# Gated cross-attention block, one core: two transpose steps of the attention exchanged with value products on TensorE

## The edit

On TensorE, turn_attention(2) moves ahead of attend(1, 1), and turn_attention(3) moves behind attend(2, 0). No instruction is added, removed or altered, and the programs of the other engines stay as they are.

```diff
             turn_attention(1)
             attend(0, 1)
             attend(1, 0)
+            turn_attention(2)
             attend(1, 1)
-            turn_attention(2)
+            attend(2, 0)
             turn_attention(3)
-            attend(2, 0)
             attend(2, 1)
             turn_x2(0)
             attend(3, 0)
```

## The computation

```python
# x (4, 256, 256), ctx (4, 256, 128), all float32; Wq, Wk (128, 128)
def _xattn(x_n, ctx):
    query = einsum('bnc,dc->bnd', ctx, Wq) + bq
    key = einsum('bnc,dc->bnd', ctx, Wk) + bk
    attention = softmax(einsum('bnd,bmd->bnm', query, key), axis=-1)
    return einsum('bln,bmn->blm', x_n, attention)

def _ffn(x_n):                      # operands of the products rounded to e4m3
    return qdot(gelu(qdot(x_n, w_gating[0])) * qdot(x_n, w_gating[1]), w_linear)   # 256 -> 1024 -> 256

x = x + tanh(g_xattn[0]) * _xattn(layernorm(x), ctx)
x = x + tanh(g_ffn[0]) * _ffn(layernorm(x))
```

## Where the time went without the edit

| | |
|---|---|
| median of 3 executions | 49.45 us (48.54 to 49.92) |
| profiled execution: time, span | 48.54 us, 46.5 us |
| granted TensorE clock, mean | 0.990 |
| PE busy | 41.4 us (89% of the span) |
| DVE (VectorE) busy | 35.7 us (77%) |
| ACT (ScalarE) busy | 27.3 us (59%) |
| POOL (GpSimd) busy | 19.8 us (43%) |
| share of the chain that ended last | PE 60%, DVE 21%, DMA 6% |

### Its profile

One profiled execution on the slowest core, in us unless ns is written; L12 is line 12 of the kernel. 1 busy time (PEld: TensorE's weight loads), 2 busy tenths in 40 slices (PEclk: granted clock), 3 DMA queues, 4 the chain that ended last, 5 costly groups with the idle time before them and its releaser, 6 DMA issues.

```text
span 46.5 us, 859 instructions
## 1 busy us (share of the span) xinstructions
PE 41.4 (89%) x245; PEld 28.4 (61%) x245; DVE 35.7 (77%) x123; ACT 27.3 (59%) x61; POOL 19.8 (43%) x40
## 2 busy tenths in 40 slices
PE   0999999999999989999999999999999999999000
PEld 0317887787878678874435675456566885885000
DVE  2101589999999999999999999189665999599700
ACT  3701446999666099753663899984569657364000
POOL 3200069981195864889107549600004990003200
PEclk9999999999999999999999999999999999999996
DMA  0599999999999996000000000000000065100092
GB/s 0 71 297 212 323 386 361 391 346 110 103 107 95 83 105 65 14 0 0 0 0 0 0 0 0 0 0 0 0 0 0 15 218 184 46 10 0 0 353 99
DMA packets 3460, 4.64 MB, mean 100 GB/s; under 512 B 384, under 2 KB 2048, under 8 KB 3456
## 3 DMA queue, kind: packets, MB, share of 16 engines
q1 hardware_dynamic: 2592, 3.80, 24.6%
q0 software_dynamic: 864, 0.79, 18.7%
HBM read 5.90 MB, written 1.05 MB: 149 GB/s over the span
## 4 chain that ended last, share of the span: by engine, by line
PE 60%; DVE 21%; DMA 6%; POOL 2%; ACT 2%; issue 1%; DVEq 1%
PE bank L667 14%; PE bank L656 14%; PE bank L679 13%; PE bank L626 8%; DMA par<-params_ctxT 6%; DVE nmax L436 5%; DVE st L412 4%; PE bank L589 4%; DVE attn L445 2%; PE bank L641 2%; DVE yo L494 2%; POOL attn L263 2%; PE bank L600 2%; PE bank L582 2%; DVE x L451 2%; PE bank L607 1%
## 5 line engine op out<-in xcount | busy, mean ns | idle before, releaser
L479 DVE SCALAR_TENSOR_TENSOR ap<-bank,gl 128x512 f16<-128x512 f32 (+1 forms) x20 | 11.6, 580 | 3.2 <-PE bank L667 1.9
L356 ACT ACTIVATE gl<-bank 128x512 bf16<-128x512 f32 (+1 forms) x20 | 10.1, 509 | 5.4 <-PE bank L656 5.2
L667 PE MATMUL bank<-xq,wg 128*128 128x512 fp8e4 (+1 forms) x40 | 10.2, 337 | 0.1
L656 PE MATMUL bank<-xq,wg 128*128 128x512 fp8e4 (+1 forms) x40 | 10.2, 336 | 0.0
L679 PE MATMUL bank<-wl,aq 128*128 128x256 fp8e4 x64 | 9.6, 273 | 0.0
L626 PE MATMUL bank<-attnT,xT_sb 128*128 128x256 f32 x32 | 8.0, 389 | 0.0
L679 PEld LDWEIGHTS bank<-wl,aq 128*128 128x128 f16 x64 | 6.1, 98 | 2.7 <-DVE aq L488 0.2
L626 PEld LDWEIGHTS bank<-attnT,xT_sb 128*128 128x128 f32 x32 | 5.6, 190 | 1.0 <-ACT attnT L336 0.4
L488 DVE TENSOR_SCALAR aq<-ap 128x512 uint16<-128x512 uint16 (+1 forms) x20 | 5.6, 285 | 0.0
L667 PEld LDWEIGHTS bank<-xq,wg 128*128 128x128 fp8e4 x40 | 3.5, 97 | 3.4 <-DVE ap L479 1.6
L276 POOL TENSOR_TENSOR yo<-ys,res 128x256 f32<-128x256 f32 x4 | 2.9, 748 | 5.7 <-ACT ys L364 5.7
(11 more groups left out here) (50 smaller groups left out, 57.3 us busy)
## 6 DMA issues: line engine op xcount, KB each, us to landing
x_sb<-x SPq DMA_DIRECT2D x4, 256.0 KB, 4.8
xT_sb<-xT SPq DMA_DIRECT2D x4, 256.0 KB, 5.1
out<-yo SPq DMA_DIRECT2D x6, 128.0 KB, 2.0
wg<-w_gating POOLq DMA_DIRECT2D x4, 128.0 KB, 6.9
par<-params_ctxT SPq DMA_DIRECT2D x1, 258.0 KB, 2.8
par<-params_ctxT SPq DMA_DIRECT2D x1, 256.0 KB, 4.3
wl<-w_linear POOLq DMA_DIRECT2D x2, 128.0 KB, 9.2
out<-yo SPq DMA_DIRECT2D x1, 256.0 KB, 2.0
```

The lines of the kernel that those rows point to most:

```text
L356: nc.scalar.activation(gl[:, s % 2, toks], gate_b[s % 2][:, toks], ACT.Gelu_apprx_tanh).then_inc(gelu_ready, 1)
L479: nc.vector.scalar_tensor_tensor(ap[:, s % NAP, toks], up_b[s % 2][:, toks], ACT_SCALE, gl[:, s % 2, toks], ALU.mult, ALU.mult).then_inc(p ...
L656: mm = nc.tensor.matmul(gate_b[s % 2][:, toks], wg8[:, c, k, 0, o:o + P], xq[:, g, k, toks], start=(k == 0), stop=(k == KC - 1))
L667: mm = nc.tensor.matmul(up_b[s % 2][:, toks], wg8[:, c, k, 1, o:o + P], xq[:, g, k, toks], start=(k == 0), stop=(k == KC - 1))
```

## Expected

TensorE was taken to hardly stand still at the change, with VectorE's in-order chain to norm2 holding turn_x2(0). Sum: 49.45 - 0.24 (idle removed) + 0.24 (returns) + 0.25 (later norm2) = 49.7 us, range 48.7 to 50.3.

## On the chip

The edit cost 1.4% of the run time.

| | before | changed |
|---|---|---|
| median of 12 executions each | 48.96 us (48.48 to 50.0) | 49.65 us (49.06 to 50.21) |
| ratio, with 95% interval | | 1.0136 [1.0079, 1.0194] |
| profiled execution: time, span | 48.54 us, 46.5 us | 49.97 us, 47.9 us |
| granted TensorE clock, mean | 0.990 | 1.000 |
| PE, DVE busy | 89%, 77% | 89%, 75% |

The ratio is taken over those executions of each kernel that lie within 1.5% of its fastest. The changed kernel is slower, by less than 2%. The first three executions of the kernel before had a median of 49.45 us; with twelve it is 48.96.

The account below looks back on a forecast made before the run.

Parts of the forecast that it names:

- The late signal: Batch 1's product signalled at about 16.25 instead of 15.79 us; VectorE's chain 0.2 to 0.3 us later, turn_x2(0) about 0.25 us.
- The wait for GpSimd: TensorE's 0.24 us idle ahead of batch 3's transposes, waiting for normalised rows: removed, then back ahead of turn_x2(0).
- the sum: Whole kernel: 49.45 - 0.24 (idle removed) + 0.24 (it returns, waiting for VectorE) + 0.25 (later norm2) = 49.7 us.
- The waits that should stay away: Batch 2's transposes, at about 14.75 us, hardly wait (rows 14.19, bank 0 14.67); nothing behind turn_x2 catches the delay up.
- The rival: First feed-forward products: late VectorE chain pushes batch 2's and 3's sums there, TensorE waits, some 50.6 us; slower by over 2%: 0.11.

## Afterwards

### Why the prediction was right

**The main cause.** The change puts four transposes of batch 2 (0.44 us) ahead of batch 1's second value product. VectorE's sums of batch 1 wait for that product and start 0.31 us later; norm2 of batch 0, which stands behind them in VectorE's program, starts 0.32 us later; TensorE's turn_x2(0) needs norm2 and starts 0.27 us later, and the first gate product too (8.77 us behind batch 1's transposes instead of 8.50). With 0.66 us of VectorE's statistics left out in both orders the sign turned: the changed order took 8.15 us for that stretch and the order before 8.49. That shows both that VectorE's chain makes the loss and that the new order is good for TensorE as long as VectorE does not hold it.

**The late signal.** The prediction had VectorE's chain start 0.2 to 0.3 us later and turn_x2(0) about 0.25 us later. Measured: 0.31 and 0.27 us. One reading in this step was off: it took turn_x2(0) of the kernel before to be waiting for norm2 already, because its weight loads showed a wait of 0.18 us. That wait cost nothing, since without the statistics turn_x2(0) started 6.21 us behind batch 1's transposes just as with them. VectorE was ready only a few hundredths ahead of TensorE (norm2 ended at 18.62 us, turn_x2(0) began at 18.73), so nearly the whole delay still came through. With only batch 2's transposes moved the stretch was again 8.77 us, so that half of the change makes the whole loss.

**The wait for GpSimd.** The prediction took it to vanish and to come back as a wait for VectorE. It did: the 0.24 us shown ahead of batch 3's transposes became 0 there, and 0.45 us stood ahead of turn_x2(0). The size was off. Worked out from starts, and not from the idle time shown, the stop in the order before is 0.41 us (0.84 from start to start where four transposes take 0.43), and removing it was worth 0.34 us where TensorE was free to use it (8.15 against 8.49 us, without the statistics). It made no error in the sum, as the same amount is taken off and added again.

**The waits that should stay away.** Batch 2's transposes, moved forward, were expected to hardly wait for the last exponentials, and they hardly did. The eight products ahead of them took 1.85 us from start to start (14.11 to 15.96), where eight of the twelve in the kernel before take 1.77 by their share (12.96 to 15.62): they came 0.08 us late at most. Nothing was to catch the delay up behind the stretch, and nothing did: 20.82 and 20.83 us from the first gate product to the last down product. The rival, a late VectorE that also stops the feed-forward steps, did not happen.

**The level and the size.** The forecast of 49.7 us against 49.65 measured is closer than the working deserves, and in part luck. It set out from 49.45 us, a median of three executions; twelve gave 48.96. Its difference was 0.25 us, and the first comparison gave a ratio of 1.0136, or 0.66 us. Timed again the ratio was 1.0046 [0.9995, 1.0098], and the means of 25 and 56 executions are 0.27 us apart, give or take 0.24. The times of one kernel spread over 1.5 us (48.48 to 50.0), most of it, as far as the traces show, because TensorE reaches full pace at another moment: two profiled executions of the kernel before had spans of 46.5 and 47.7 us and took 8.50 us for the stretch in both. Compared at the same moment of the fall of the granted clock near the end, which moves with the moment of full pace, the spans are 0.25 us apart (46.96 and 47.21, by a straight line through 26 and 18 executions). So 0.27 us is the cost that the traces show and the times bear out, and the rest of the first difference is put down to which executions were met.

The Trainium skill says in "Perfetto Trace Analysis", section "Optimization Strategy", to look for the gaps on the engine that bounds the kernel and to make what they wait for start sooner or complete faster. The traces here agree with that: the gap at batch 3's transposes was real (0.41 us by starts), but the change filled it with work and made nothing that TensorE waits for start sooner, and it held up the signal on which the next wait depends (VectorE's sums, 0.31 us later).

### What to carry to other kernels

Before moving work ahead of a matmul, look at who takes its result: if that engine runs its chain without idle time and the chain ends in something that the matmul engine will need, the moved work comes back as a later wait: of 0.44 us moved here, norm2 came 0.32 us later and the matmul behind it 0.27. Two engines that reach a join at the same moment (8.50 us with VectorE's statistics, 8.49 without) can't be made faster by serving one of them; 0.34 us was there for TensorE only once VectorE was relieved too. And where executions of the same program spread by 1.5 us, measure a change of 0.3 us from a common event inside the trace, not from two medians.

### What was unexpected of the hardware

The moment of full pace on TensorE moved by over 2 us between two executions of one program, the kernel before, and with it the span by 1.2 us (46.5 and 47.7). The warm-up matmuls start at 1.18 us in both, yet the pairs of projections ran 0.85 us apart until about 7 us in one execution and 0.43 us apart from 5.03 us in the other. The granted clock in the profile shows 1.00 in both stretches, so the slow start is seen in the distance of like matmuls and not in that column; at the end of the span the column does show the fall to 0.50.

In the Trainium skill, "TensorE: Matmul & The Clock Gate", section "What you observe", the change to full pace comes at another moment in each run, by 500 ns to either side. That it varies agrees with the traces here; the size is larger here, over 2 us between two executions.

The idle time shown ahead of a matmul is smaller than the stop: 0.23 us shown, 0.41 us by the distance of starts, as the ends of matmuls are modelled and reach past the next start when nothing waits (0.60 us shown for four transposes that take 0.43).
